# Loading image and weight rows in row-pair order instead of reordering them in the copies

## The edit

The loads take the rows of chunk (h, r) from 256h + 2p + r for partition p. The transposed columns are then in row-pair order already. The high part of the weight is written by a contiguous copy, the low part by one contiguous operation instead of two strided ones, and the centring copy of the images reads four contiguous runs of 128 in place of every second element.

```diff
@@ load_natural
             for c in range(CHUNKS):
-                part = src[:, c * P:(c + 1) * P, 2 * BW * i:2 * BW * (i + 1), :].rearrange("b p w k -> p (b w k)")
+                h, r = divmod(c, 2)
+                rows = src[:, 2 * P * h:2 * P * (h + 1), 2 * BW * i:2 * BW * (i + 1), :]
+                part = rows.rearrange("b (p r) w k -> r p (b w k)", r=2)[r]
                 eng.dma_start(Zx[:, 8 * i:8 * (i + 1), c, :], part.rearrange("p (g n) -> p g n", g=8))\
                    .then_inc(arrived[i], 16)
@@ weight transform, ScalarE
-            def paired(a):
-                return a.rearrange("p (h r i) -> p h i r", h=HALVES, r=2)
-
-            def natural(a):
-                return a.rearrange("p (h i r) -> p h i r", h=HALVES, r=2)
...
-                    nc.scalar.activation(paired(a_stage[:, g % AS, 0, :]), natural(f_bank(g)), ACT.Copy,
-                                         scale=a_scale)\
+                    nc.scalar.activation(a_stage[:, g % AS, 0, :], f_bank(g), ACT.Copy, scale=a_scale)\
                       .then_inc(f_hi, 1)
@@ weight transform, VectorE
-                    low = None
-                    for h in range(HALVES):
-                        half = slice(h * 2 * P, (h + 1) * 2 * P)
-                        low = nc.vector.scalar_tensor_tensor(
-                            a_stage[:, g % AS, 1, half].rearrange("p (r i) -> p i r", r=2),
-                            f_bank(g)[:, half].rearrange("p (i r) -> p i r", r=2), a_scale,
-                            a_stage[:, g % AS, 0, half].rearrange("p (r i) -> p i r", r=2),
-                            ALU.mult, ALU.subtract)
-                    low.then_inc(f_lo, 1)
+                    nc.vector.scalar_tensor_tensor(a_stage[:, g % AS, 1, :], f_bank(g), a_scale,
+                                                   a_stage[:, g % AS, 0, :], ALU.mult, ALU.subtract).then_inc(f_lo, 1)
@@ image, forward transform
                 def f_in(g):
-                    return ps[:, g % AHEAD, :].rearrange("p (i r) -> p r i", r=2)
+                    return ps[:, g % AHEAD, :].rearrange("p (h r i) -> p r h i", h=HALVES, r=2)
 
                 def f_centred(g):
-                    return xt[:, g % XTS, :].rearrange("p (r i) -> p r i", r=2)
+                    return xt[:, g % XTS, :].rearrange("p (r h i) -> p r h i", h=HALVES, r=2)
```

## The program it belongs to

```python
# layer 0
Ahat = einsum('Ddc,kc->Ddk', weight, M)       # M: 16x16 DCT matrix
Xhat = einsum('Ndnc,kc->Ndnk', gn(x), M)
Chat = einsum('Ddk,Ndnk->NDnk', Ahat, Xhat)
x = x + einsum('NDnk,kc->NDnc', Chat, M)
# layer 1
x = x + conv3x3(gn(x), filters) + bias        # 'SAME', NHWC
```

## Baseline

| | |
|---|---|
| time, median of 3 runs | 4462.68 us (4461.37 to 4463.08) |
| profiled execution | span 4461.4 us |
| busy over the span | PE 3928.4 us (88%), DVE 2555.4 (57%), ACT 1829.7 (41%) |
| transfers | 711.83 MB, mean 160 GB/s |
| weight loaded | 0 to about 61 us of the span |
| last load of the first image landed | about 272 us |
| first centring copy of the first image | 284.9 us |

### One profiled run, no edit

How to read it: one execution, slowest core, us unless ns; L and a number is a source line. 1 busy time by engine, 2 the same in 40 slices (tenths; PEclk the granted TensorE clock), 3 DMA queues, 4 the chain that set the end, 5 groups by cost and what they waited for, 6 DMA issues and landing times. The chain is left out here.

```text
span 4461.4 us, 92067 instructions
## 1 busy us (share of the span) xinstructions
PE 3928.4 (88%) x38886; PEld 2849.9 (64%) x38886; DVE 2555.4 (57%) x4175; ACT 1829.7 (41%) x2706; POOL 0.2 (0%) x4
## 2 busy tenths in 40 slices
PE   2569989899879998799898998899987998989989
PEld 1256459845678458764597546884577744985459
DVE  5973278614875167741886238861587417872275
ACT  3962146412535136331474125451363413742255
POOL 0000000000000000000000000000000000000000
PEclk9989999899989999999998999999998999999999
DMA  7654268534675257642685337752567426764353
GB/s 192 183 186 143 93 148 231 202 116 112 171 213 196 100 127 194 211 156 85 135 239 201 128 104 169 221 200 97 125 176 217 173 95 132 214 209 137 96 126 130
DMA packets 668503, 711.83 MB, mean 160 GB/s; under 512 B 37136, under 2 KB 594192, under 8 KB 668048
## 3 DMA queue, kind: packets, MB, share of 16 engines
q1 hardware_dynamic: 665488, 705.40, 54.3%
q10 hardware_dynamic: 2560, 0.08, 0.0%
HBM read 420.14 MB, written 285.21 MB: 158 GB/s over the span
## 5 line engine op out<-in xcount | busy, mean ns | idle before, releaser
L620 PE MATMUL banks<-image,arena 128*128 128x512 f16 x6144 | 1327.5, 379 | 11.3 <-DVE image L748 11.3
L684 PE MATMUL banks<-taps_hi,arena 128*128 128x96 f16 (+3 forms) x15360 | 1078.4, 209 | 55.1 <-DVE stage L876 31.4
L684 PE MATMUL banks<-taps_lo,arena 128*128 128x96 f16 (+3 forms) x7680 | 1073.7, 209 | 0.0
L620 PEld LDWEIGHTS banks<-image,arena 128*128 128x128 f16 x6144 | 600.5, 98 | 735.9 <-DVE image L748 12.8
L684 PEld LDWEIGHTS banks<-taps_hi,arena 128*128 128x128 f16 x15360 | 997.9, 98 | 58.8 <-DVE stage L876 34.1
L752 DVE COPY image<-banks 128x512 f32<-128x512 f32 x128 | 88.6, 692 | 1173.6 <-PE banks L620 1173.6
L684 PEld LDWEIGHTS banks<-taps_lo,arena 128*128 128x128 f16 x7680 | 714.2, 98 | 0.2
L647 PE MATMUL banks<-transposed,idct_scaled 128*128 128x512 f32 x1024 | 534.9, 605 | 64.8 <-DVE image L765 59.2
L712 ACT ACTIVATE image<-banks 128x512 f32<-128x512 f32 x128 | 76.5, 598 | 1203.7 <-PE banks L620 1203.7
L605 PE MATMUL banks<-dct_scaled,transposed 128*128 128x128 f32 x4096 | 545.5, 277 | 0.0
L726 ACT ACTIVATE arena<-image,small 128x512 f16<-128x512 f32 x512 | 414.9, 810 | 237.6 <-PE banks L684 228.2
(11 more groups left out here) (93 smaller groups left out, 2332.3 us busy)
## 6 DMA issues: line engine op xcount, KB each, us to landing
image<-in_x SPq DMA_DIRECT2D x256, 512.0 KB, 6.6
arena<-a_split SPq DMA_DIRECT2D x256, 512.0 KB, 4.1
x_transposed<-transposed SPq DMA_DIRECT2D x256, 512.0 KB, 2.6
stage<-x_transposed SPq DMA_DIRECT2D x512, 256.0 KB, 5.0
out<-stage SPq DMA_DIRECT2D x496, 256.0 KB, 3.7
image<-in_L_conv_weight SPq DMA_DIRECT2D x32, 512.0 KB, 7.4
a_split<-stage SPq DMA_DIRECT2D x64, 256.0 KB, 2.9
out<-stage SPq DMA_DIRECT2D x16, 224.0 KB, 2.5
```

The costliest lines, as they stand in the source:

```text
L620: last = nc.tensor.matmul(bank, a_ring[:, k % 2, c, w_part, o * P:(o + 1) * P], Z16[:, :, c, x_part, k, :], start=(c == 0 and w_part == 0 ...
L684: last = nc.tensor.matmul(bank[:, rows, cols_out], h_ring[:, g % HSLOTS, s, u, at_row:at_row + P], t_part[:, sets, lo * C:hi * C], start=( ...
```

## Forecast, written ahead of the run

ScalarE and VectorE were taken to bound the weight transform; afterwards transfers would, at 14 us a round against 22, saving 75 us: 4462.7 - 75 = 4388 us. Predicted 4389 us, range 4372 to 4412 us.

## On the chip

Faster: a run takes 1.8% less time than it did.

| | before | after |
|---|---|---|
| time, median of 4 runs each | 4462.02 us (4456.6 to 4463.08) | 4382.24 us (4380.65 to 4383.85) |
| profiled execution, span | 4461.4 us | 4380.7 us |
| first centring copy of the first image | 284.9 us | 209.8 us |
| from there to the end | 4176.5 us | 4170.9 us |
| stores of the weight, first to last issue | 85.0 to 265.9 us | 81.0 to 190.9 us |

The ratio is 0.9824 (95% interval 0.9810 to 0.9837): 79.8 us less. In the two profiled executions 75.1 us of it (284.9 - 209.8) lie ahead of the first image.

The account below looks back on a forecast made before the run.

Parts of the forecast that it names:

- What bound the weight transform: Weight transform ahead of the images: ScalarE and VectorE bound the pace through row-reordering copies, 2.80 us a group.
- What the copies would cost: Weight transform: high part from 2685 ns to 597 ns, low part from two times 1441 ns to 742 ns, as contiguous operations elsewhere.
- The new bound: Weight transform after the change: transfers bind, 2.1 MB stored and 2.1 MB loaded at 302 GB/s, 14 us a round against 22.
- second sum: Weight transform: load issue after group 8i+6, about 11 us landing, statistics at group 8i+12, some 3 us to next issue; 14 us.
- TensorE's 1.56 us a group: Weight transform after the change: TensorE's need per group, taken from its busy time over 53.5 groups.
- The end of the phase: End of weight transform: last landing at 197 us instead of 272 us, tail of statistics and scales still 12 us; 75 us less.
- The images: Within the eight images: centring reads in another order, but TensorE is busy without a break, so nothing was counted.
- The way to slower: Loads: wider row stride halves the rate, weight load 61 us more, rounds some 8 us each, about 4515 us; slower 0.04.

## Review

### Why the prediction was right

The forecast was 4389 us; 4382.24 us was measured. The kernel became 79.8 us faster because the two parts of the transformed weight are no longer written to `stage` with a hop for every two-byte element. 75.1 us of it lie in the weight transform, whose pace fell from 2.87 to 1.74 us a group, where the transfers now bind (a group is 8 columns of the weight, 64 in all). With the load order left as it was and only the sequence changed in which ScalarE and VectorE go through these elements, the kernel took 4380.2 us against 4453.99 us before on the same chip, and its first image started 74.4 us sooner.

- **What bound the weight transform.** The prediction held that ScalarE and VectorE both set the pace of the weight transform ahead of the first image, 2.80 us a group. The stores show 2.87 us. Right in substance, but the two were not level. With ScalarE's writes alone in order the pace was 2.61 us and VectorE was busy without a break; with VectorE's alone it stayed at 2.88 us. ScalarE was the bound, VectorE 0.26 us behind it.
- **What the copies would cost.** Forecast from other lines' contiguous operations of the same shape: 0.6 us and 0.74 us. Measured: 687 ns and 740 ns, where it had been 2696 ns and twice 1440 ns. A ScalarE copy of 597 ns was the row used (the centring copy, 683 ns in the same trace, came nearer); the scaled copy took 0.09 us more, which mattered to nothing, since ScalarE was then busy in only 56.68 of 80 us.
- **The new bound.** The prediction didn't take the slower copying engine's time for the new pace (VectorE's 0.74 us for the low part and 0.68 us of statistics, 1.42 us) but counted bytes: the stores of eight groups and the loads of the first image that go out with them are 4.2 MB, at 302 GB/s 14 us. Measured: 1.74 us a group, 13.9 us a round, with the DMA engines full at 307 GB/s. This step made the sum. By VectorE's time alone the pace would have come out at 1.42 us and the gain some 20 us too large. With half of the first image's load left out the pace fell to 1.32 us and the first image started 27.3 us sooner, which shows that the transfers did bind. The prediction had a second sum, the loop from a load's issue over its landing and its statistics to the next issue, which also gave 14 us; no run tells the two apart.
- **TensorE's 1.56 us a group.** Too high: with half of the first image's load left out it ran at 1.32 us. It stood beside a larger term, so it did not enter the sum.
- **The end of the phase.** Forecast: last landing at 197 us, 12 us of tail, 75 us less. Measured: VectorE got the last rows at 196.69 us, the first centring began 13.1 us later, and the image started 75.1 us sooner.
- **The images.** Forecast: nothing, and the same load rate with rows 64 KB apart. The weight load ran at 279 GB/s in its first 60 us (276 before), the centring copies took 682 and 742 ns (683 and 743 before). But the measured gain is 4.7 us larger than 75.1 us. The kernel with the new load and the old slow copies was timed twice at 0.9979 (0.9969 to 0.9989) and 0.9984 (0.9975 to 0.9993) of the kernel before, 9 and 7 us, while its prologue was less than 1 us shorter. So a few us may come from the load order or the centring's read within the images. They could not be found in the traces, where that part of the same kernel differed by 9.8 us between two executions, and kernels with the load and the images of before show as much: with only VectorE's writes in order the kernel took 8.0 us less, 2.3 of them from its prologue, with only ScalarE's 24.1 us less, 19.0 of them from its prologue. The cause of these us is open. The 75 us were forecast; that the time came out a few us below the forecast is not to its credit.
- **The way to slower.** A load rate halved by the wider row stride did not come: 279 GB/s against 276.

The Trainium skill, in *SBUF — State Buffer*, section "Door 1: The DMA port swizzle", says that consecutive accesses have to fall into the same 16 bytes of SBUF at least twice to run at the full rate. The old writes to `stage`, which lies in SBUF, jumped 256 bytes for every element and did not, and this case's traces agree: by the records they cost ScalarE 2696 ns where writes in order cost 687 ns. No run varied the length of the hop or the size of the element, so the 16 bytes themselves are not shown here. The same passage speaks of 8 bytes for PSUM, for matmuls. Reads of a bank by ScalarE with a step of two float32 elements cost nothing in these runs (687 ns with and without).

### What to carry to other kernels

Where a copy must permute, let it run in the order of its writes and put the step on the PSUM side's reads, before changing anything upstream; a step of two float32 elements there cost nothing here. Two engines that hand a buffer on at nearly the same pace have to be sped up together to win most of it: their limits were 0.26 us a group apart here, and alone they gave 19.0 and 2.3 us, together 74.4 us. After a compute bound is lifted, count the bytes of the same stretch at the rate at which the transfers ran when full; that gave the pace here within 1%.

### What the runs showed of the hardware

- Going through two-byte elements of `stage` with a hop of 256 bytes cost about 3 ns an element on ScalarE and 2 to 3 ns on VectorE, where the hop is in the write and in the read of the high part. These are estimates from the paces: ScalarE, busy without a break, took 2.87 us a group for one plain copy and one high part, where the ordered ones take 589 + 687 ns; that is 1.6 us more for 512 elements. VectorE, busy without a break with only ScalarE's writes in order, took 2.61 us a group, where two ordered low operations and the statistics take 2 x 472 + 684 ns; that is 1.0 us more for 512 elements. From its first start to its last end a pair of low operations took 1.6 us more with the hop than without:

```profile
141.70 2.47 DVE L455 SCALAR_TENSOR_TENSOR stage<-banks,small,stage 128x256 f16<-128x256 f32 x2
```

```profile
141.88 0.87 DVE L449 SCALAR_TENSOR_TENSOR stage<-banks,small,stage 128x256 f16<-128x256 f32 x2 [1.38 <-ACT stage L435]
```

The mean records (2696 against 687 ns, 1440 against 472 ns) would give 3.9 and 3.8 ns, but they overlap. Relieving one engine did not shorten the other's records (1443 ns on VectorE with ScalarE in order, 2819 ns on ScalarE with VectorE in order), so it is no contention between the two.
- A record's duration can hold time spent behind the instruction ahead of it: the plain ScalarE copy of 128x512 read 1072 ns behind hopping copies and 589 ns behind ordered ones, with the same code.
- With stores and loads in one queue the DMA engines held 307 GB/s over 80 us (299 GB/s with the old load and ordered writes); loads alone came to 276 to 279 GB/s.
